# Attention with weight rounding woven in: single-operation pieces, a moved second piece, and turns that wait for their chunk

## What was changed

Each of the three operations of the fourth piece becomes a piece of its own, so a chunk has nine pieces and the rounding takes 72 places in place of 56. The second piece of a cycle is issued behind the shift of that cycle, where it was ahead of the last four maxima. A fill is transposed as soon as the chunks that it reads are rounded, in the batches after the one in which the last of them ends; the fills of `w_up`'s tiles are ordered by tiles first and channel halves second, with the copy's indices to match.

```diff
@@ vector, step
-                    for piece in quantiser.pieces_at(i, g, 1):
-                        quantiser.arithmetic(dve, piece)
-
                     if runs(i, g, 1):
                         for t in range(GROUP):
                             row_max(i, g + 1, t, 1, near[t], 0)
...
                         nc.vector.scalar_tensor_tensor(shift[:, :, :, 1], top[:, ahead % 2, :, :], -1.0, shift[:, :, :, 0],
                                                        ALU.mult, ALU.subtract).then_inc(shift_ready, 1)
+                    for piece in quantiser.pieces_at(i, g, 1):
+                        quantiser.arithmetic(dve, piece)
@@ WeightQuantiser
-    PIECES = 7
+    PIECES = 9
@@ __init__
-        for c in range(CC):
-            for i in range(0, self.WU, 4):
+        for i in range(0, self.WU, 4):
+            for c in range(CC):
...
-        last = places[len(self.pieces) - 1][0]
-        free = [(b, g) for b in range(last + 1, BATCH) for g in (0, 2, 3)]
-        self.turns = dict(zip(free, range(len(self.fills))))
+        ends = {}
+        for (b, g, n), piece in self.pieces.items():
+            ends[piece // self.PIECES] = b
+        self.turns, free = {}, [(b, g) for b in range(self.FIRST_BATCH, BATCH) for g in (0, 2, 3)]
+        for n in range(len(self.fills)):
+            place = next(p for p in free if p[0] > ends[self.chunk_of(n)] and p > max(self.turns, default=(0, 0)))
+            self.turns[place] = n
...
+    def chunk_of(self, n):
+        return max(at + width - 1 for at, width in self.fills[n]) // self.CHUNK
@@ arithmetic
             v.tensor_scalar(w, w, BELOW_ONE, None, ALU.mult).then_inc(done, 1)
+        elif part == 4:
             dve.wait_ge(done, before + 5)
             v.tensor_scalar(power.bitcast(I32), w.bitcast(I32), EXPONENT_BITS, None, ALU.bitwise_and).then_inc(done, 1)
+        elif part == 5:
             dve.wait_ge(done, before + 6)
             v.tensor_scalar(power, power, 1.0, None, ALU.max).then_inc(done, 1)
-        elif part == 4:
+        elif part == 6:
...
-        elif part == 5:
+        elif part == 7:
@@ turn
-        pe.wait_ge(self.done, 10 * self.chunks)
+        pe.wait_ge(self.done, 10 * (self.chunk_of(n) + 1))
@@ copy_out
-            c, i = n // (ups // CC), 4 * (n % (ups // CC))
+            c, i = n % CC, 4 * (n // CC)
```

## What the kernel has to compute

```python
# attention: 16 heads of 16, lifted to a latent of 32, rotated, causal
att = jnp.einsum('bhql,bhkl->bhqk', q_for_k, k_lat) * L ** (-0.5)
att = jax.nn.softmax(jnp.where(causal, att, -jnp.inf), axis=-1)
y_lat = jnp.einsum('bhqk,bhkl->bhql', att, v_lat)

# feed-forward: activations and weights rounded in blocks of 16
def fp4_quant_dequant(x):
    xb = x.reshape(shape[:-1] + (shape[-1] // BLOCK, BLOCK))
    scale = jnp.maximum(jnp.max(jnp.abs(xb), axis=-1, keepdims=True) / 6.0, 1e-12)
    xn = xb / scale
    idx = jnp.searchsorted(_MID, jnp.abs(xn))
    return (_GRID[idx] * jnp.sign(xn) * scale).reshape(shape)
# w_gate, w_up: 704 x 256; w_down: 256 x 704
```

## The kernel as it stood

| what | value |
|---|---|
| time, median of 3 runs | 2249.23 us |
| the profiled execution: its own time / its span | 2245.83 us / 2244.1 us |
| busy over the whole span: TensorE, VectorE, ScalarE, GpSimd | 97%, 77%, 47%, 53% |
| VectorE busy, 560 to 660 us (rounding going on) | 86.97 of 100 us |
| VectorE busy, 660 to 760 us (rounding over) | 72.09 of 100 us |
| rounding: first, last operation | 93.9 us, 654.4 us |
| rounding, mean of one: L1026, L1029, L1031 | 0.693, 0.674, 0.364 us |
| L1034, L1037, L1039, L1041 | 1.179, 0.836, 1.040, 0.798 us |
| L1044, L1047, L1050 | 1.107, 1.089, 1.185 us |
| longest of L1039 | 1.407 us |
| the weights' transposes (L1056) | 34, median 0.273 us, from 704.4 to 888.7 us |

### Its profile

The page is one execution under the profiler, slowest core; times in us unless marked ns, Lnnn a source line. Parts: engine busy times, 40 slices in busy tenths (PEclk is TensorE's granted clock), DMA queues, the critical chain, the costliest instruction groups (busy, mean ns, idle before and its releaser), DMA issues.

```text
span 2244.1 us, 92167 instructions
## 1 busy us (share of the span) xinstructions
PE 2186.6 (97%) x37362; PEld 1540.2 (69%) x37362; DVE 1718.1 (77%) x4980; ACT 1060.2 (47%) x2707; POOL 1192.8 (53%) x1680
## 2 busy tenths in 40 slices
PE   9999999999999999999999999998999999999997
PEld 5566565656556555556777777777888888887775
DVE  5788888888887777769999999994555555556997
ACT  4655665656666665552222222222444444443444
POOL 4555555655655555536666666674344444442334
PEclk9999999999999999999999999998999999999999
DMA  4111111211121111111210101100011111111232
GB/s 150 58 49 58 67 63 63 67 58 58 67 67 58 68 58 58 50 52 31 68 33 30 33 31 32 42 24 29 28 33 36 34 33 33 37 49 38 87 94 76
DMA packets 101634, 117.83 MB, mean 53 GB/s; under 512 B 10672, under 2 KB 80080, under 8 KB 101456
## 3 DMA queue, kind: packets, MB, share of 16 engines
q1 hardware_dynamic: 101456, 115.44, 15.8%
HBM read 48.29 MB, written 33.55 MB: 36 GB/s over the span
## 4 chain that ended last, share of the span: by engine, by line
PE 92%; DVE 4%; issue 2%; ACT 1%; POOL 0%; DVEq 0%; ACTq 0%; POOLq 0%
PE ps_state L1734 10%; PE ps_down L1373 7%; PE ps_gate L1366 7%; PE ps_up L1366 7%; PE ps_near L812 6%; PE ps_far L592 5%; PE ps_near L584 5%; PE ps_far L584 4%; PE ps_near L592 3%; PE ps_far L627 3%; PE ps_far L611 3%; PE ps_far L604 3%; PE ps_state L1765 3%; PE ps_state L1737 2%; PE ps_r L2152 2%; PE ps_v L2163 2%
## 5 line engine op out<-in xcount | busy, mean ns | idle before, releaser
L1616 ACT ACTIVATE r_state<-ps_state 128x64 f32<-128x64 f32 x1024 | 228.4, 223 | 288.7 <-PE ps_state L1737 283.9
L1734 PE MATMUL ps_state<-r_state,later_pairs_a 64*64 64x32 f32 x8192 | 338.3, 219 | 24.4 <-ACT r_state L1616 11.7
L1734 PEld LDWEIGHTS ps_state<-r_state,later_pairs_a 64*64 64x64 f32 x8192 | 298.2, 135 | 76.1 <-issue 56.3
L1737 PE MATMUL ps_state<-r_state,later_pairs_a 64*64 64x32 f32 x8192 | 334.8, 220 | 1.2 <-issue 1.1
L480 DVE CUSTOM_DVE_ANT_0 ps_near<-ps_near,mask 128x512 f32<-128x512 f32 (+1 forms) x512 | 270.4, 589 | 83.6 <-PE ps_near L584 83.5
L340 POOL TENSOR_SCALAR_AFFINE_SELECT probsT<-probsT 128x512 f32<-128x512 f32 x256 | 160.6, 640 | 266.1 <-ACT probsT L460 168.2
L1737 PEld LDWEIGHTS ps_state<-r_state,later_pairs_a 64*64 64x64 f32 x8192 | 289.7, 135 | 0.4 <-issue 0.4
L480 DVE CUSTOM_DVE_ANT_0 ps_far<-ps_far,mask 128x384 f32<-128x384 f32 (+1 forms) x512 | 198.3, 457 | 33.6 <-PE ps_far L584 32.5
L1256 POOL TENSOR_TENSOR f_fp<-f_rounded,f_scale 128x960 f32<-128x960 f32 (+2 forms) x67 | 117.3, 1751 | 162.7 <-DVE f_rounded L1345 162.7
L1278 ACT ACTIVATE f_silu<-ps_gate 128x704 f32<-128x704 f32 x64 | 48.4, 757 | 285.8 <-PE ps_gate L1366 285.8
L592 PE MATMUL ps_far<-Q,K 32*128 32x256 f32 (+2 forms) x1536 | 181.2, 416 | 1.2 <-ACT probsT L457 0.5
(11 more groups left out here) (218 smaller groups left out, 5411.7 us busy)
## 6 DMA issues: line engine op xcount, KB each, us to landing
q_swap<-q_sin SPq DMA_DIRECT2D x128, 128.0 KB, 2.1
k_swap<-k_sin SPq DMA_DIRECT2D x128, 128.0 KB, 2.1
xT<-in_xT_dram SPq DMA_DIRECT2D x16, 512.0 KB, 3.7
xtok<-in_x_dram SPq DMA_DIRECT2D x16, 512.0 KB, 3.8
x_rows<-x SPq DMA_DIRECT2D x16, 512.0 KB, 2.9
f_x<-x_rows SPq DMA_DIRECT2D x64, 128.0 KB, 2.1
x_rows<-f_x SPq DMA_DIRECT2D x64, 128.0 KB, 1.8
r_x<-x_rows SPq DMA_DIRECT2D x64, 128.0 KB, 2.1
```

What stands on the lines that cost most here:

```text
L1616: nc.scalar.activation(state[:, j % 2, banks, :, t, 0, :], sums[j % 2][:, banks, :, now], ACT.Tanh).then_inc(state_ready[t], 1)
L1734: nc.tensor.matmul(sums[j % 2][half(v), stays, c, now], A[half(v), 3 * q, c, :], last[half(v), stays, c, :], start=False, stop=True, skip_ ...
L1737: out = nc.tensor.matmul(sums[j % 2][half(1 - v), changes, c, now], A[half(v), 3 * q + 1 + was, c, :], last[half(v), changes, c, :], start ...
```

## Forecast, written ahead of the run

TensorE was taken to set the pace in attention, with about 6.9 us lost to the quantiser; 5.7 of it would come back, so 2249.2 - 5.7 = 2243.5 us, range 2240 to 2248.5.

## Measured

The edit hardly moved the run time (-0.46%).

The changed kernel takes 2238.13 us (median of six runs, 2236.03 to 2239.32) against 2249.24 us before (six runs, 2247.06 to 2250.75): ratio 0.9954, 95% interval 0.9944 to 0.9964, so 11.1 us faster. The profiled execution took 2237.81 us over a span of 2236.1 us, 8.0 us shorter than the span before. VectorE is busy for 1718.6 us against 1718.1, so no work was saved.

The account below looks back on a forecast made before the run.

Parts of the forecast that it names:

- The batch between them: Attention, batch between the two summed stretches: 63.00 us, 3.5 over, put down to the granted clock's dip to 0.98, left out.
- 5.7 of the 6.9 us back, and 1.2 left for slips: Attention batches: 6.9 us lost to the quantiser, 5.7 regained, 1.2 left for slips through the reciprocal and query rotation.
- A piece of three operations holds up the row maxima: Attention, quantiser's three-operation piece: about 2.7 us by their means, delays row maxima, so TensorE waits for a free bank.
- The second piece of a cycle stands ahead of the four near maxima that TensorE needs at once: Attention cycle: second way to the 6.9 us loss, the second piece delaying four near maxima; no separate size given.
- The weights' turning merely comes earlier: Transposes of the rounded weights in attention: same work in sum, done earlier and overlapped with more pieces.
- The other side: Attention: slip before the next cycle's maxima not absorbed, 24 second pieces at 0.4 us cost 9.6; about 2253 us; slower 0.06.

## Looking back

### Why the gain was twice as large as predicted

The main cause of the 11.1 us: a piece of three VectorE operations of the weights' rounding (the joined piece) stood in the same stretch of a cycle as GpSimd's rotations of the keys and queries, took up to 4.0 us there, delayed the row maxima, and held up TensorE, which sets the pace and had to wait for a bank of scores to come free (a hold); in the trace of the kernel before TensorE's clock halved once behind such a hold. With the pieces single and nothing else but the earlier turns, the kernel gained all of it (ratio 0.9954, as with the whole change). With the second piece's move alone, or the earlier turns alone (the transposes of the weights done as soon as their chunks are rounded), it gained nothing that can be measured (0.9994 both). In the profile, the nine batches from 91 to 637 us, in which the weights are rounded, had lost 10.44 us against undisturbed ones. Five of the eight joined pieces stood in first places (behind the query rotation, beside GpSimd's rotations), three in second places (ahead of the last four maxima of a cycle in the kernel before, behind the shift in the changed one).

**"The batch between them took 63.00, 3.5 us over, but in it the granted clock dipped to 0.98 [...]; I take that as the clock's and leave it."** This is the step that failed. The prediction set a long batch of four cycles aside as the clock's doing. The clock fell behind a hold, not before it: the joined piece ended at 490.61 us, TensorE resumed at 493.74, and the fall followed, in windows of 2 us from 494 on (0.85, 0.50, 0.79 of full speed). With the second piece moved and the joined pieces kept, that cycle still had its hold (16.40 in place of 14.62 us) but no fall of the clock; in the kernel before it took 17.91. So 1.8 us was the hold and 1.5 us a clock that the hold had brought down. With 0.2 us in the cycle ahead of it, all of this went with the change: 3.5 us that the prediction had left out. Of this the hold is there each time, while the fall varies between executions: the trace with the earlier turns alone has two falls, that with the move alone none. All seven falls of the clock between 60 and 930 us, in the seven traces, came in a cycle with a joined piece in its first place, and none in the three kernels without such a piece. The Trainium skill's page "TensorE: Matmul & The Clock Gate", section "Part 1: The HAM clock gate", says that the clock is set by how busy the array has been of late; this trace agrees: from 60 to 930 us the clock stood at 1.00 while TensorE was fed and fell only behind the hold.

**"5.7 of the 6.9 us back, and 1.2 left for slips."** Mis-sized: 0.19 us was left in nine batches. I had allowed at most 1.4 us for an operation behind the shift, the longest of one line; one of another line had taken 1.63 us in the kernel before, in a first place. In the second place an operation takes 0.43 or 0.70 us, and about 1.4 us of slack stayed.

With these two the sum of the nine batches comes out: 10.44 - 0.19 = 10.25 us. The last cycles of attention ran 1.1 us shorter, with the clock below 1.00 for less time; that is a fall at the seam of two layers, which both kernels have, and I did not test it. So in the profiled execution attention ended 11.3 us earlier, and 3.3 us of that were lost again behind it, where TensorE's clock was lower at the start of the recurrence (0.79 against 0.86 from 1528 to 1576 us). That leaves the 8.0 us between the two profiled spans; the 11.1 us are between medians, and the 3 us between these two figures no trace explains. Whether the loss behind attention belongs to the change is open: from 1500 to 1620 us the clock stood at half for 20 to 24 us in the three traces of kernels that gained and for 10 to 17 us in the four others, one trace of each.

**"A piece of three operations holds up the row maxima."** Right, and shown: the eight joined pieces cost 9.3 of the 10.44 us, and a fourth operation in them made the kernel 12.5 us slower. But its length, "about 2.7 us by their means", was a mean over kinds: 3.95 us with all three operations beside GpSimd's rotations, 2.99 with two, 1.37 with none. In the kernel before the pieces of 2.99 us cost 0 and 0.79 us, those of 3.95 us and over 1.76 and more; with the earlier turns alone, the piece that had cost nothing took 3.95 us in the same spot and cost 0.74. With the three operations joined again but placed only behind the shift, where they took 1.37 us, the whole gain stayed (ratio 0.9950). The Trainium skill's page "SBUF — State Buffer", section "Who interferes with whom", says that VectorE and GpSimd share a pair of ports, which one instruction holds to its end while the other is blocked. The traces agree: a one-source operation of the piece took 0.43 us alone; beside a rotation it took 1.08 to 1.41 us and ended 0.28 to 0.30 us behind the end of one of GpSimd's instructions.

**"The second piece of a cycle stands ahead of the four near maxima that TensorE needs at once."** A real wait, but small: the three joined pieces there cost 1.6 us together, and nothing behind the shift. With single pieces no difference between the two places could be measured.

**"The weights' turning merely comes earlier."** Right: the ten fills lengthen their cycles by 6.0 us before and 5.9 after.

**The other side (24 second pieces slipping 0.4 us each).** It did not happen; the transposes apart, no cycle was lengthened by more than 0.15 us.

### What to carry to other kernels

Where TensorE's records look unbroken, time the cycles by an event that comes once in each, and set the long ones beside what ran in them. Before a dip of the clock is taken as a cause by itself, look at what TensorE waited for just ahead of it; here the dip belonged to that wait. And before a background operation is placed by its mean duration, split the mean by place: the same three operations took 1.4 us in one part of the cycle and up to 4.0 us beside GpSimd's work.

### What the runs showed of the hardware

An element-wise VectorE operation on 528 columns with one source (float, and one on int32) took 0.42 to 0.44 us alone and 1.08 to 1.52 us beside GpSimd's two-input operations; those with two sources took 0.70 us alone and mostly 1.35 us beside them. The maximum over blocks of the same columns took 0.69 to 0.70 us in both cases. A hold of about 1.8 us of TensorE left the clock at 1.00 in some cycles and brought it to half speed in others: with a joined piece of the same length, the same cycle took 17.91 us in one execution and 16.40 us in another.
